# Two cross attentions with a new layout: padded dimension-by-token queries and keys, fp32 scores on four row tiles, the maximum carried as a query row

## The chip, the cores and the metric

The kernel runs as one program on the 8 NeuronCores of one Trainium2 chip. Cores 2b and 2b+1 share batch element b. The metric is device time in microseconds of the slowest core; a span is the time from the first to the last instruction of one core. Engines: PE is the matrix engine (PEld its weight loads), DVE, ACT and POOL are the vector, scalar and GpSimd engines, SP issues the DMAs.

## The reference

A two-layer decoder on a stream x of 4 x 256 tokens x 128 channels, with a context of 4 x 256 tokens x 96 channels. The six stages are called A to F in the kernel. The two that change are B and E:

```python
x = x + L0_attn(norm(x))           # A: windowed self attention
x = x + L0_xattn(norm(x), ctx)     # B: 8 heads of 16, 256 queries, 256 keys
x = x + L0_ffn(norm(x))            # C: 16 experts, 2 chosen, and a shared one
x = x + L1_attn(norm(x))           # D: retention, 16 heads of 8
x = x + L1_xattn(norm(x), ctx)     # E: 16 heads of 8; scores clipped to +-10000
x = x + L1_ffn(norm(x))            # F: 8 experts, 2 chosen

# both cross attentions
q = x @ Wq + bq;  k = y @ Wk + bk;  v = y @ Wv + bv
attn = softmax(q @ k.T * dh ** -0.5)      # per head, over the 256 keys
out = (attn @ v) @ Wo + bo
```

Everything is fp32. The scores of B and E have large biases in the keys, so the kernel computes them to fp32 accuracy and subtracts each row's maximum before the exponential.

## The kernel before

Each core computes stages A to D for all 256 tokens of its batch element and then E and F for its own 128 tokens. The order of the work is written out by hand: `PLAN` is one list of step names such as `B.s1`, and each engine walks through that list and executes the steps it has a function for. Engines meet through semaphores only. `busy` steps are idle matmuls (128x512 bf16, line 552); `A.busy.7.10` is ten of them into bank 7.

A cross attention before the change has these steps.

- **Keys.** PE projects the context to tokens by channels (`kv`, L566). DVE adds the bias (L1092). To get fp32 accuracy out of bf16 matmuls, each number is split into three bf16 parts: ACT casts (L900), POOL subtracts (L443, L450). The six products that matter stand side by side in a stack `k_st`; PE transposes the stack (`kt`, L583) and ACT copies it out as `kT_st` (L928). For E this is done early, partly in stage C.
- **Queries.** PE projects each tile of 128 tokens (L590), DVE adds the bias (L1107), DVE, ACT and POOL split (L1117 to L1126, L900, L460 to L469), PE transposes (L607), ACT and DVE copy (L937, L940, L1137).
- **Maxima.** Scores with the queries on partitions (`s1`, L638), four groups of two banks; DVE takes the negated maximum over 256 keys for four head-tiles at a time, 1024 columns (`mx`, L1152). In B the first two groups are the first query tile and the last two the second; in E they are half of the heads each.
- **Turned maxima.** The maxima are split into two (B) or three (E) bf16 parts on POOL for the first half (L480 to L491) and on DVE for the second (L1163 to L1174), transposed (`mt`, L618) and copied (L946, L1143).
- **Scores for the exponential.** Eight units of 512 columns with the keys on partitions (`s2`, L659), to which a selector matmul adds the maxima (`s2m`, L670). ACT applies exp to each unit (`p`, L950), in E DVE clips it (`pc`, L1179).
- **Values.** Per unit, 4 matmuls on column tiles of 32 for the sums (`den`) and 4 for the values (`pv`), both at L681. DVE takes the reciprocal (`on`, L1185) and multiplies (L1189); PE projects (`y`, L701); DVE adds the residual (L1081). Then the norm of the next stage follows: statistics and moments on DVE, root on POOL (L426), scaling on DVE, a transpose on PE, a copy.

Retention D, which does not change, already uses row tiles: its scores (L839) are four fp32 matmuls of 32 rows x 512 columns to four banks for each tile of 128 tokens, and DVE or ACT reads 1024 columns of the result.

```python
for g in range(QUADS):
    r = slice(32 * g, 32 * g + 32)
    last = mm(ps[:, 4 * k + g, :], kTd[r, k * P:(k + 1) * P], qTd[r, k].rearrange("p a l -> p (a l)"),
              start=True, stop=True)
```

## Time and profile before

| | us |
|---|---|
| median of 3 runs | 104.95 |
| lowest and highest | 104.35, 111.96 |
| the profiled execution's own time | 104.22 |
| its span, slowest core (3) | 102.4 |
| spans of the 8 cores | 101.3 to 102.4 |

| engine | busy us | share | instructions |
|---|---|---|---|
| PE | 88.3 | 86% | 847 |
| PEld | 57.2 | 56% | 847 |
| DVE | 63.4 | 62% | 193 |
| ACT | 36.2 | 35% | 85 |
| POOL | 22.0 | 21% | 56 |

The profiled execution is one of its own, 104.22 us, of which 102.4 us are the span. The busy share of PE contains 27.2 us of idle matmuls (98 of them). A matmul on fp32 data appears as two instructions (two passes), so one matmul of the program counts twice. The chain that ended last lies 61% on PE, 22% on DVE and 6% on POOL.

### The profile page before, as it was taken

To read this page: it belongs to the slowest core of one execution; us is meant where nothing else is said; L and a number is where in the kernel's file an instruction comes from. 1 tells how busy PE (TensorE), PEld (TensorE's weight loads), DVE (VectorE), ACT (ScalarE), POOL (GpSimd) and SP (SyncE) were. 2 spreads that over 40 slices of the span, in tenths; PEclk is the share of its full clock that TensorE was granted. 3 is DMA by queue.
4 is the path that set the end of the run, shared out by engine and by line. 5 is a ranking of instruction groups with operands and counts; after the bars stand their busy time and mean duration, and the time that the engine had idled before them with its cause. 6 is when DMAs were issued, how large, how long until landed. Compare 5 with 4: busy or idle time off the path is not lost.

```text
span 102.4 us, 2171 instructions; the slowest of 8 cores (101.3 to 102.4 us)
## 1 busy us (share of the span) xinstructions
PE 88.3 (86%) x847; PEld 57.2 (56%) x847; DVE 63.4 (62%) x193; ACT 36.2 (35%) x85; POOL 22.0 (21%) x56
## 2 busy tenths in 40 slices
PE   5989977788999788999999699968897999998390
PEld 2359735365867537986884444533344577637170
DVE  1525985749704754798965489764549955546801
ACT  5117587536659212763110143000320458001320
POOL 7700256502100630040003107123002100020500
PEclk9999999999999999999999999999999999999965
DMA  3999999920000000000000000000000000000000
GB/s 70 154 229 211 312 285 318 346 82 0 0 6 0 0 0 6 0 3 0 0 0 0 0 0 6 3 0 0 3 0 6 0 0 6 0 0 6 0 0 26
DMA packets 1675, 5.33 MB, mean 52 GB/s; under 512 B 320, under 2 KB 928, under 8 KB 1536
## 3 DMA queue, kind: packets, MB, share of 16 engines
q1 hardware_dynamic: 1664, 5.18, 18.6%
q8 instruction: 7, 0.11, 0.4%
q14 instruction: 4, 0.03, 0.1%
HBM read 5.12 MB, written 0.07 MB: 51 GB/s over the span
## 4 chain that ended last, share of the span: by engine, by line
PE 61%; DVE 22%; POOL 6%; issue 4%; ACT 4%; DVEq 0%; POOLq 0%
PE ps L552 13%; PE ps L753 8%; PE ps L681 7%; PE ps L670 5%; DVE nmx L1152 5%; PE ps L791 4%; POOL rstd L426 3%; PE ps L659 3%; PE ps L861 2%; PE ps L799 2%; PE ps L545 2%; PE ps L638 2%; DVE xn L1067 2%; PE ps L701 2%; DVE pA L1296 1%
## 5 line engine op out<-in xcount | busy, mean ns | idle before, releaser
L552 PE MATMUL ps<-idle_in 128*128 128x512 bf16 x98 | 27.2, 407 | 1.2 <-DVE idle_in L1386 1.2
L552 PEld LDWEIGHTS ps<-idle_in 128*128 128x128 bf16 x98 | 9.3, 104 | 10.7 <-issue 3.4
L426 POOL TENSOR_TENSOR rstd<-mv,neghalf 128x1 f32<-128x1 f32 x10 | 5.4, 552 | 25.2 <-DVE mv L1063 25.2
L950 ACT ACTIVATE pT<-ps 128x512 f32<-128x512 f32 x16 | 9.0, 598 | 3.8 <-PE ps L670 3.3
L889 ACT COPY xnT<-ps 128x128 f32<-128x128 f32 x6 | 1.6, 265 | 24.0 <-PE ps L545 24.0
L1152 DVE TENSOR_REDUCE nmx<-ps 128x4 f32<-128x1024 f32 x8 | 9.2, 1218 | 1.3 <-PE ps L638 1.3
L753 PE MATMUL ps<-xnT,pack 128*128 128x256 f32 x36 | 9.2, 390 | 0.0
L753 PEld LDWEIGHTS ps<-xnT,pack 128*128 128x128 f32 x36 | 6.4, 190 | 0.9 <-issue 0.2
L968 ACT ACTIVATE th<-ps 128x256 f32<-128x256 f32 x9 | 3.3, 384 | 7.3 <-PE ps L753 6.9
L670 PE MATMUL ps<-shiftT,head_sel 128*128 128x128 bf16 x64 | 5.6, 220 | 0.0
L791 PE MATMUL ps<-pack,hT 128*128 128x128 f32 x36 | 5.1, 283 | 0.0
L670 PEld LDWEIGHTS ps<-shiftT,head_sel 128*128 128x128 bf16 x64 | 3.7, 97 | 2.5 <-issue 2.4
L791 PEld LDWEIGHTS ps<-pack,hT 128*128 128x128 f32 x36 | 4.7, 191 | 0.6 <-DVE hT L1253 0.2
L1236 DVE SCALAR_TENSOR_TENSOR ga<-th,ps 128x256 f32<-128x256 f32 x9 | 3.8, 418 | 2.0 <-ACT th L968 1.9
L545 PE MATMUL ps<-pack,xn 128*128 128x128 f32 x10 | 3.2, 322 | 1.8 <-DVE xn L1067 1.7
L1185 DVE RECIPROCAL rden<-ps 128x128 f32<-128x128 f32 x3 | 2.9, 952 | 3.0 <-PE ps L681 3.0
L701 PE MATMUL ps<-pack,oT 128*128 128x128 f32 x12 | 2.6, 313 | 2.0 <-DVE oT L1375 0.7
L1179 DVE TENSOR_SCALAR pT<-pT 128x512 f32<-128x512 f32 x8 | 3.3, 423 | 1.5 <-ACT pT L950 1.4
L545 PEld LDWEIGHTS ps<-pack,xn 128*128 128x128 f32 x10 | 1.6, 157 | 4.4 <-DVE xn L1067 4.4
L1241 DVE SCALAR_TENSOR_TENSOR hT<-ga,ps 128x256 f32<-128x256 f32 x9 | 3.8, 418 | 0.1
L1322 DVE TENSOR_TENSOR scm<-ps,pack 128x1024 f32<-128x1024 f32 x3 | 3.5, 1218 | 0.4 <-PE ps L839 0.4
L701 PEld LDWEIGHTS ps<-pack,oT 128*128 128x128 f32 x12 | 1.7, 188 | 3.4 <-DVE oT L1189 1.4
(209 smaller groups left out, 163.1 us busy)
## 6 DMA issues: line engine op xcount, KB each, us to landing
pack<-pack_dram SPq DMA_DIRECT2D x1, 1736.0 KB, 13.5
pack<-pack_dram SPq DMA_DIRECT2D x1, 897.0 KB, 15.7
pack<-pack_dram SPq DMA_DIRECT2D x1, 772.0 KB, 16.8
rows_sb<-rows_dram SPq DMA_DIRECT2D x1, 576.0 KB, 7.0
pack<-pack_dram SPq DMA_DIRECT2D x1, 321.5 KB, 2.9
pack<-pack_dram SPq DMA_DIRECT2D x2, 128.0 KB, 11.4
wctx_sb<-wctx_dram SPq DMA_DIRECT2D x1, 192.0 KB, 5.5
xin<-x_dram SPq DMA_DIRECT2D x1, 128.0 KB, 2.4
```

Source lines behind the costliest of these rows:

```text
L426: G.tensor_tensor(rstd[:, k:k + 1], mv[:, k, 1:2], neghalf[:, 0:1], ALU.pow).then_inc(sem("rs"), 1)
L545: tr(ps[:, T_BANK[stage][k], 0:P], xn[:, k, :], ident).then_inc(sem(f"xt{k}"), 1)
L552: mm(ps[:, bank, :], idle_in[:, 0:P], idle_in[:, :], start=True, stop=True)
L670: last = mm(ps[:, U_BANK[k], g * P:(g + 1) * P], head_sel[:, 2 * g + j % 2, :], shiftT[:, u, :], start=False, stop=True, skip_group_check= ...
L681: last = mm(ps[32 * g:32 * g + 32, banks[stage][u], 0:P], lhs(HEADS[stage] // QUADS * g + j, j, t), pT[:, k, g * P:(g + 1) * P], start=(k ...
L701: mm(ps[:, Y_BANK[stage][k], 0:DM], oT[:, k * P:(k + 1) * P], W[f"{stage.lower()}_wo"], start=True, stop=True).then_inc(sem("y"), 1)
L753: last = mm(ps[:, k % 4, n * SEQ:(n + 1) * SEQ], lhs, xnT[:, :], start=True, stop=True)
L791: last = mm(ps[:, 7, t * DM:(t + 1) * DM], hT[:, k, t * P:(t + 1) * P], w, start=(k == 0 and t == 0), stop=(k == BLOCKS), skip_group_check ...
L950: A(pT[:, k, :], ps[:, U_BANK[k], :], ACT.Exp, scale=(DM // HEADS[stage]) ** -0.5).then_inc(sem("p"), 1)
L1152: V.tensor_reduce(o, pair(2 * w, SEQ), AX.X, ALU.max, negate=True).then_inc(sem("mx"), 1)
L1236: V.scalar_tensor_tensor(ga[:, k % 2], th[:, k % 3], 1.0, ps[:, k % 4, 0:SEQ], ALU.add, ALU.mult).then_inc(sem("ga"), 1)
L1241: V.scalar_tensor_tensor(hT[:, k], ga[:, k % 2], 0.5, ps[:, k % 4, SEQ:2 * SEQ], ALU.mult, ALU.mult).then_inc(sem("h"), 1)
```

## The change

Queries and keys of B and E are projected straight into channel-by-token form, with the weights' columns placed so that every head has its own 32 rows (B) or 16 rows (E) of two 128-row tiles; the rows between are padding with zero weights. The host also sets one padding row of each head's key bias to 1. Scores are fp32 matmuls of 32 rows, four row tiles into four banks. Nothing is split into parts.

- `kp` (PE) projects the keys, ACT adds the bias per partition (`kz`). For E, POOL makes two masked copies `kE` (`kx`), one for each head of a row tile, which serve the maxima only.
- `q` (PE) projects to `Q_BANK`; ACT, and in B also DVE, copy with the bias (`qzA`, `qzV`).
- DVE writes the negated maxima into the column of `shift` that belongs to the row of ones. A transposing fp32 matmul of `shift` is added onto the projected queries, which are still in PSUM (`mt`); ACT (first half) and DVE (second half) copy the result as `qS` (`qdA`, `qdV`). The scores for the exponential then come out already shifted. In E a `clamp` step (`cl`) stands between.
- Units for exp and clip are 1024 columns, 4 per stage in place of 8 of 512; a `den` or `pv` step is 8 matmuls in place of 4.
- The identity matrix travels with x in the first DMA (128 to 192 KB) and no longer with pack1; the bias rows are 5 in place of 9; the key weights in `wctx` are 256 columns each in place of 128.
- The idle matmuls at the start are 9 in place of 10, and two steps of 2 stand in C where the transposes of E's keys were.

```diff
-                for n in range(8):
-                    T, t = 4 * k + n // NT, n % NT
-                    at = (8 * t + T) * P
-                    last = tr(o[0:r, n, :], k_st[stage][:, at:at + r], ident_bf[:, :])
-                last.then_inc(sem("kt", stage), 1)
...
+                for T in range(2):
+                    last = mm(ps[:, KP_BANK[stage], T * SEQ:(T + 1) * SEQ], W[f"{stage.lower()}_wk"][:, T * P:(T + 1) * P], ctx_in[:, :],
+                              start=True, stop=True)
+                last.then_inc(sem("kp"), 1)
...
             def scores_max(stage, k):
+                r, gs = ((0, (0, 1, 2, 3)), (1, (0, 1)), (1, (2, 3)))[k]
...
+                elif k == 1:
+                    pe.wait_ge(sem("qzA"), due("qzA", stage))
+                else:
+                    pe.wait_ge(sem("mx"), due("mx", stage, 1))
+                for T in range(2 if stage == "B" else 1):
+                    for g in gs:
+                        if stage == "B":
+                            last = mm(ps[:, S1_BANK["B"][r][g], T * SEQ:(T + 1) * SEQ], qC["B"][row_tile(g), T, r * P:(r + 1) * P],
+                                      kC["B"][row_tile(g), T, :], start=True, stop=True)
+                        else:
+                            last = mm(ps[:, S1_BANK["E"][r][g], :], qC["E"][row_tile(g), r, :],
+                                      kE[row_tile(g), r].rearrange("p a n -> p (a n)"), start=True, stop=True)
+                last.then_inc(sem("s1"), 1)
...
+            def shift_queries(stage, k):
+                    pe.wait_ge(sem("mx"), due("mx", "B", 2 * (k + 1)))
+                    for T in range(2):
+                        last = mm(ps[:, Q_BANK["B"][T], k * P:(k + 1) * P], shift["B"][:, k, T, :], ident,
+                                  start=False, stop=True, skip_group_check=True)
...
             def scores_exp(stage, k):
+                if r == 0:
+                    pe.wait_ge(sem("qdA"), due("qdA", stage))
+                    pe.wait_ge(sem("mx"), due("mx", stage, 3))
+                else:
+                    pe.wait_ge(sem("mx"), due("mx", stage))
+                    pe.wait_ge(sem("qdV"), due("qdV", stage))
+                    pe.wait_ge(sem("p"), due("p", stage, 1))
+                for t in range(NT):
+                    for T in range(2 if stage == "B" else 1):
+                        for g in range(QUADS):
+                            bank = S2_BANK[stage][2 * r + g // 2][g % 2]
+                            if stage == "B":
+                                last = mm(ps[:, bank, (2 * t + T) * P:(2 * t + T + 1) * P], kC["B"][row_tile(g), T, t * P:(t + 1) * P],
+                                          qS["B"][row_tile(g), T, r * P:(r + 1) * P], start=True, stop=True)
...
-                A(pT[:, k, :], ps[:, U_BANK[k], :], ACT.Exp, scale=(DM // HEADS[stage]) ** -0.5).then_inc(sem("p"), 1)
+                A(pT[:, 2 * k:2 * k + 2, :], two_banks(*S2_BANK[stage][k]), ACT.Exp, scale=(DM // HEADS[stage]) ** -0.5).then_inc(sem("p"), 1)
...
+            def clamp(stage, k):
+                v = shift["E"][:, k].rearrange("p (h c) -> p h c", c=16)[:, :, DE]
+                V.tensor_scalar(v, v, -CLAMP / DE ** -0.5, (CLAMP - TINY) / DE ** -0.5, ALU.max, ALU.min).then_inc(sem("cl"), 1)
```

The plan moves steps on PE and DVE. PE in attention B, from the transposed input to the first values, before (`q_st` are the stacked queries, `shiftT` the turned maxima; a count is that of matmuls):

```order
L590 MATMUL ps<-pack,xnT 128x128
L552 MATMUL ps<-idle_in 128x512 x6
L607 MATMUL ps<-ident_bf,q_st 96x128 x8
L552 MATMUL ps<-idle_in 128x512 x2
L638 MATMUL ps<-kT_st_B,qT_st 128x256 x4
L607 MATMUL ps<-ident_bf,q_st 96x128 x8
L638 MATMUL ps<-kT_st_B,qT_st 128x256 x4
L552 MATMUL ps<-idle_in 128x512 x2
L659 MATMUL ps<-qT_st,kT_st_B 128x128 x8
L638 MATMUL ps<-kT_st_B,qT_st 128x256 x8
L618 MATMUL ps<-ident_bf,shifts 16x128
```

and now (line numbers of the changed kernel; `qC` and `kC` are the padded queries and keys, `qS` the shifted queries):

```order
L499 MATMUL ps<-xnT,pack 128x256 x2
L468 MATMUL ps<-idle_in 128x512 x2
L527 MATMUL ps<-kC_B,qC_B 128x256 x16
L540 MATMUL ps<-first,shift_B 128x128 x2
L468 MATMUL ps<-idle_in 128x512 x2
L565 MATMUL ps<-qS_B,kC_B 128x128 x16
L540 MATMUL ps<-first,shift_B 128x128 x2
L586 MATMUL ps<-pT,ones_b 32x128 x8
L565 MATMUL ps<-qS_B,kC_B 128x128 x16
```

The two transposes of queries (L607) are gone, all score matmuls of the maxima stand in a row, and each half of the scores for the exponential is one step of 16 matmuls behind its `mt`.

DVE in attention E, from the scaled norm to the reciprocal, before (`nmx` are the negated maxima, `nmr` the rest after a split):

```order
L1107 TENSOR_TENSOR zq<-ps,rows_sb 128x128
L1117 CAST q_st<-zq 128x16x8
L1120 TENSOR_TENSOR rq<-zq,q_st 128x128
L1123 CAST q_st<-rq 128x16x8
L1126 TENSOR_TENSOR q_st<-rq,q_st 128x16x8
L1137 COPY qT_st<-ps 112x4x128
L1152 TENSOR_REDUCE nmx<-ps 128x2x2 x4
L1163 TENSOR_SCALAR nmx<-nmx 128x4x2
L1166 CAST shifts<-nmx 128x8
L1170 TENSOR_TENSOR nmr<-nmx,shifts 128x4x2
L1172 CAST shifts<-nmr 128x8
L1174 TENSOR_TENSOR shifts<-nmr,shifts 128x8
```

and now:

```order
L1008 TENSOR_REDUCE shift_E<-ps 128x4 x2
L1014 TENSOR_SCALAR shift_E<-shift_E 128x8
L1008 TENSOR_REDUCE shift_E<-ps 128x4 x2
L1014 TENSOR_SCALAR shift_E<-shift_E 128x8
L992 SCALAR_TENSOR_TENSOR qS_E<-ps,pack 128x256
L1020 TENSOR_SCALAR pT<-pT 128x1024 x4
L1026 RECIPROCAL rden<-ps 128x128
```

Everything before the first reduction has left DVE, the clamp of the first half stands between the second and the third reduction, and the clips are 4 of 1024 columns where 8 of 512 stood.

## Rows read from the trace of the kernel before

**Rows 1.** The page: granted TensorE clock in 40 slices, in tenths.

```profile
PEclk9999999999999999999999999999999999999965
```

**Rows 2.** Timeline, attention B: start us, us, engine, line, operation, shapes, count [idle, releaser].

```profile
17.61 0.29 DVE L1072 COPY xnT<-ps 128x128 f32<-128x128 f32 x1 [0.42 <-PE ps L545]
...
22.59 4.62 DVE L1152 TENSOR_REDUCE nmx<-ps 128x4 f32<-128x1024 f32 x4 [0.71 <-PE ps L638]
...
26.75 2.06 ACT L950 ACTIVATE pT<-ps 128x512 f32<-128x512 f32 x4 [0.56 <-PE ps L670]
...
29.91 2.65 ACT L950 ACTIVATE pT<-ps 128x512 f32<-128x512 f32 x4 [1.09 <-PE ps L670]
...
35.99 0.29 DVE L1081 TENSOR_TENSOR xs<-ps,xr 128x128 f32<-128x128 f32 x1 [0.46 <-PE ps L701]
```

**Rows 3.** Timeline, attention E.

```profile
72.25 0.46 PE L590 MATMUL ps<-pack,xnT 128*128 128x128 f32 x2 [0.45 <-ACT xnT L889]
...
76.00 4.62 DVE L1152 TENSOR_REDUCE nmx<-ps 128x4 f32<-128x1024 f32 x4 [0.55 <-PE ps L638]
...
84.24 2.65 ACT L950 ACTIVATE pT<-ps 128x512 f32<-128x512 f32 x4 [1.07 <-PE ps L670]
...
87.90 0.96 DVE L1185 RECIPROCAL rden<-ps 128x128 f32<-128x128 f32 x1 [0.55 <-PE ps L681]
...
89.77 0.29 DVE L1081 TENSOR_TENSOR xh<-ps,xr 128x128 f32<-128x128 f32 x1 [0.58 <-PE ps L701]
```

**Rows 4.** Timeline, score matmuls of retention D, on four row tiles.

```profile
59.80 0.34 PEld L839 LDWEIGHTS ps<-qTd,kTd 32*128 32x128 f32 x8 [0.37 <-issue]
...
59.83 2.20 PE L839 MATMUL ps<-qTd,kTd 32*128 32x512 f32 x16 [0.21 <-DVE qTd L1310]
...
61.03 3.49 DVE L1322 TENSOR_TENSOR scm<-ps,pack 128x1024 f32<-128x1024 f32 x3 [0.35 <-PE ps L839]
```

**Rows 5.** Weight loads of line 839: count, ns min/median/max, first and last start, shapes.

```profile
L839 PEld LDWEIGHTS ps<-qTd,kTd x16: 181/182/184, 59.8 to 61.0; 32*128 32x128 f32 x16
```

**Rows 6.** Groups by shape: line, engine, operation, shapes, count | busy us, mean ns.

```profile
L1280 DVE TENSOR_SCALAR qT<-ps,pack 128x256 f32<-128x256 f32 x1 | 0.5, 486 | 0.9 <-PE ps L709 0.9
...
L1179 DVE TENSOR_SCALAR pT<-pT 128x512 f32<-128x512 f32 x8 | 3.3, 423 | 1.5 <-ACT pT L950 1.4
...
L1163 DVE TENSOR_SCALAR nmx<-nmx 128x8 f32<-128x8 f32 x1 | 0.2, 175 | 0.0
...
L1022 ACT COPY scm<-ps 128x1024 f32<-128x1024 f32 x1 | 1.0, 1012 | 0.6 <-PE ps L839 0.6
...
L995 ACT COPY pTA<-ps 128x128 f32<-128x128 f32 x3 | 0.8, 265 | 1.2 <-PE ps L725 1.1
```

**Rows 7.** Chain that ended last, in order of time: start us, us, line.

```profile
7.41 0.43 PE ps L710 x2
...
31.60 0.33 PE ps L670 x4
...
31.93 1.23 PE ps L681 x40
...
41.15 0.45 PE ps L583 x8
```

**Rows 8.** Timeline, stage A.

```profile
1.18 4.45 PE L552 MATMUL ps<-idle_in 128*128 128x512 bf16 x10 [1.18 <-DVE idle_in L1386]
...
10.11 0.72 POOL L437 TENSOR_TENSOR xr<-xin,rows_sb 128x256 f32<-128x256 f32 x1 [5.24 <-DMA rows_sb<-rows_dram]
...
10.15 0.77 DVE L1296 TENSOR_SCALAR pA<-pA,rsA,pack 128x128 f32<-128x128 f32 x1
...
11.03 0.35 DVE L1296 TENSOR_SCALAR pA<-pA,rsA,pack 128x128 f32<-128x128 f32 x1
```

**Rows 9.** Windows: stretch, us, busy (count) PE PEld DVE ACT POOL, PEclk, DMA.

```profile
94.00:97.00 3.00, 1.53 (x8) 0.72 (x6) 2.55 (x8) 0.83 (x2) 1.40 (x2) 1.00 0.00 0
...
97.00:100.20 3.20, 2.85 (x12) 2.18 (x12) 0.46 (x3) 0.72 (x2) 0.00 (x0) 0.67 0.00 0
```

More of the change, by code:

```diff
@@ new lines, in cross_lift @@
+                    dve.wait_ge(sem("kv"), due("kv", "E"))
+                    dve.wait_ge(sem(f"v{stage}_set"), 1)
+                at = (stage == "E") * SEQ
+                src = ps[:, 5, at:at + SEQ].rearrange("p (t h d) -> p t h d", t=NT, h=heads)
+                bias = row[f"{stage.lower()}_bv"].rearrange("p (h d) -> p h d", h=heads)
+                for t in range(NT):
+                    last = V.tensor_tensor(v_st[stage][:, t, k:heads:share, dh * k:dh * (k + 1)], src[:, t, k:heads:share, :],
+                                           bias[:, k:heads:share, :], ALU.add)
@@ L1427, with placed, column @@
     const = {n: v.astype(np.float32) for n, v in const.items()}
+    place_b = np.full((2, P), -1)
+    place_e = np.full((2, P), -1)
+    for T in range(2):
+        for g in range(QUADS):
+            place_b[T, 32 * g:32 * g + DB] = DB * (4 * (g % 2) + 2 * T + g // 2) + np.arange(DB)
+            for a_ in range(2):
+                place_e[T, 32 * g + 16 * a_:32 * g + 16 * a_ + DE] = DE * (4 * (2 * (g % 2) + a_) + 2 * T + g // 2) + np.arange(DE)
+    def placed(w, place, rest=0.0):
+        return np.where(place.reshape(-1) >= 0, w[..., np.maximum(place.reshape(-1), 0)], rest).astype(np.float32)
+    def column(b, place, rest=0.0):
+        return placed(b, place, rest).reshape(2, P).T
     def experts(w):
```

577 lines of the change are left out of this document (198 added, 379 removed).

## The prediction

> **What bounds the kernel now.** I read the page first. Its clock line [rows 1] is at full speed until the last two slices, so nearly all times below are times of an engine order, not of a slow clock. The chain that ended last lies 61% on PE and 22% on DVE, but a share over six different stages prices nothing, so I went to the timeline of the two stages that change and noted, for each, when its reductions start, when its exponentials start and end, and when its output is there.
>
> Attention B [rows 2]: the second tile of the transposed input is there at 17.90 (17.61 + 0.29). The four maxima start at 22.59, 4.7 us later; in between lie bias, splitting, transposing and copying of queries, one engine at a time. They take 4.62 together, 1.16 each. The first exponential starts at 26.75, the first four take 2.06. The last four start at 29.91 and take 2.65: ACT needs 0.52 each but they come every 0.68, because PE puts selector and value matmuls between them. The residual of the second tile starts at 35.99.
>
> Attention E [rows 3]: the query projection starts at 72.25, the maxima at 76.00, the last exponentials at 84.24 and end at 86.89, the reciprocal at 87.90, the residual at 89.77. So in both stages the chain is: preparation of queries, DVE's maxima, a hop over small operations, exponentials, sums. I take each against the new order.
>
> **Prices.** The central one is a group of fp32 scores on four row tiles. D's scores are that: the first four matmuls of 512 columns start at 59.83 and DVE reads them at 61.03, 1.2 us [rows 4]. The row holds 16 passes, eight per group of four matmuls. All groups of the change that carry all four row tiles hold exactly 512 columns per tile (2x256, 4x128, 1x512, 2x256), so I price each at **1.2**. Bounds: streaming alone is 0.85, twice the 0.43 that an fp32 matmul of 256 columns (two passes) takes on the chain with others behind it [rows 7]; above, see the first rival. One fp32 matmul of 128 columns is 0.46 from start to reader [rows 3], of which 0.21 (half of 0.43) is streaming and 0.25 latency; two are 0.7. ACT from PSUM is 0.27 for 128 columns and 1.01 for 1024, DVE with a scalar per partition 0.49 for 256 [rows 6]. A clip of 512 is 0.42 and of 8 columns 0.18 [rows 6], which makes about 0.5 ns a column and 0.7 for 1024 (not under 0.42, not over 0.85). Eight sum or value matmuls are 16 passes at 1.23/40 us, 0.5 [rows 7].
>
> **Attention B, new order.** Both query projections wait for both halves of xnT: 17.90, a hop of 0.1, 0.43 + 0.43 + 0.25 gives 19.1. DVE's copy 0.49: 19.6. Score group 1.2: maxima start at **20.8**, 1.8 earlier. The removed splitting, transposing and copying is that gain. The maxima themselves are untouched: they end at 22.0, 23.1, 24.3 and 25.4. The other two score steps (k = 1, 2) lie under them; the third waits for the first reduction at 22.0 and is needed at 24.3.
>
> First half: `mt` after the second maximum, 23.15 + 0.71; two ACT copies 0.55; 24.45, when the third maximum has just freed its banks too; score group 1.2 gives 25.65 for the first exponential against 26.75, gain 1.1. So this hop costs 2.5 where it was 1.8: two fp32 matmuls, two copies and a whole round of scores replace a small transpose, one copy and a selector matmul. 0.7 of the early gain is given back here. Two exponentials of 1024 take 2.03, as four of 512 did.
>
> Second half: `mt` is queued behind the scores, 25.6 + 0.7 = 26.3; DVE's two copies 0.6 = 26.9; then a sum step of 0.5, which stands ahead of the scores on PE, 27.45; scores 1.3 = 28.75; exponentials 2.03 = 30.8 (they were done at 32.56). Last sum step 0.5, projection 0.46: 31.75. As before, DVE does residual and statistics of the first tile ahead of the second reciprocal: 0.3 + 0.3 + 0.95 + 0.3 and hops give 33.7; projection 0.5: residual of the second tile at 34.2 against 35.99. I count **1.7**.
>
> Changes of tiling on PE: the four selector matmuls between value matmuls take 0.33 on the chain where streaming is 0.21 [rows 7], so a change costs about 0.1 when nothing waits for it. I added 0.1 once per half. The Trainium skill, TensorEngine Tiling (Array Packing), Key Properties, says that a change of tiling mode, not of tile, drains the engine. Priced as the whole latency of 0.25 in place of 0.1 it would add 0.15 at some four places on the path, 0.6 us in all; the row is for a change to and from full mode and I go by it.
>
> **Attention E.** 72.25 + 0.43 + 0.25 = 72.95; the first ACT copy 0.27 = 73.25; score group 1.2: maxima at **74.5**, 1.5 earlier. The second maximum ends at 76.8, clamp 0.2, `mt` 0.46, two ACT copies 0.55: 78.1. The clamp stands between the second and third maximum on DVE, so the third ends at 78.2, and the scores wait for it too: 79.45. Exponentials 2.03. Fourth maximum 79.35, clamp, `mt` 0.46, DVE copy 0.49: 80.6; the first exponential has just ended (80.5); scores 1.3: 81.9; exponentials: 83.95, where they ended at 86.89. Clip 0.7: 84.7. Sum step 0.5 + 0.25: reciprocal at 85.5 against 87.90. **2.4**. More than in B, since the five small POOL and DVE operations of a three-part split went and no second tile waits behind it.
>
> **Elsewhere.** Start: nine idle matmuls at 0.43 end 0.4 earlier than ten [rows 8]; the identity adds half to the first DMA, which may make the input up to 0.3 later, with xn ready 0.5 before PE needed it. 0.2, between 0 and 0.4. Sharing step in A: DVE's first scaling takes 0.77 and its like 0.35, and the long one lies beside POOL's 0.72 us operation that starts at 10.11, when the bias rows land [rows 8]. The rows are now 320 KB in place of 576 and land some tenths earlier (96 KB more of context weights stand ahead of them), so that overlap should mostly go: 0.3, between 0 and 0.4. POOL no longer has a key subtraction just ahead of the roots of B: 0.1. Cover: POOL's four masked copies of E's keys, some 0.7 each, lie at 17 to 20 beside DVE operations that read PSUM; they are needed 50 us later. C: two transposing steps of 0.45 [rows 7] become idle matmuls of 0.43, so PE's chain stays; ACT loses two copies of 1.01 there and `th` steps come sooner, counted as zero.
>
> Sum: 1.7 + 2.4 + 0.2 + 0.3 + 0.1 = 4.7. Against the profiled execution's own 104.22 (span 102.4 and 1.8 around it) that is **99.5**. The median of the three runs shown is 104.95, the lowest 104.35: the profiled execution stands at the lower end. 2% of 104.95, about what a measurement can tell from none, is reached below 102.85.
>
> **Rival 1, the weight loads don't hide.** A load for a row tile takes 0.18 [rows 5], and an fp32 pass of 128 columns streams in 0.11 (a quarter of 0.43), one of 256 in 0.21. In D the pass streams 512 columns, which hides a load easily. With short passes each may cost load and stream: B's maxima group 4 x (0.18 + 0.21) = 1.6 in place of 0.85, each of its two later groups 8 x (0.18 + 0.11) = 2.3, E's later two 1.6. Extra: 0.7 + 2.9 + 1.5 = 5.1, so 104.6, no change. For it: nothing in the trace streams so little per load on row tiles. Against: eight loads of D are issued within 0.34 us [rows 4], so loads of different tiles and of the second pass run beside the first pass. Chance 0.10; a half of it (102) is inside my range.
>
> **Rival 2, the clock, slower than before.** PE's work between the waits for DVE shrinks. In the tail PE is busy 1.53 of 3.0 us at full clock and then gets 0.67 on average [rows 9]: waiting there cost it its clock. If that happens in B, its matmuls on the path (projections, score groups, `mt`, sums: some 6 us) double, and E's some 4 us likewise: 99.5 + 10 = 109.5. It decides from about 7.5 us of doubled work (107.05). Against: in the new order PE's waits between groups in B and E are 0.4 to 0.7 us, no longer than now, and idle matmuls are kept in them. Chance 0.03.
>
> **Rival 3, more is gained.** ACT's relief in C lets `th`, gates and hidden steps run ahead, and PE's small waits there shrink by 1; with the score groups at 1.0 and the starts in full, some 2 more: 97.5. Chance 0.10. That the change doesn't do what it says (fewer steps, larger units) is excluded by the instruction order shown.
>
> **How the numbers follow.** Forecast 0.77, rivals 0.10, 0.03, 0.10. The forecast's own range is 98.2 to 101.5 (score groups 0.85 to 1.5, clip 0.42 to 0.85, drains, the start's ends). I extend it to 97.8 and 102.4. Faster: 0.77 + 0.10 and nearly nothing of rival 1, 0.87; same 0.10; slower 0.03.
>
> **What would show it.** Right: maxima start 2.9 us after xnT in B and 2.2 after the start of the projection in E, still 1.16 apart; the first exponential 4.8 after them; four exponentials of about 1.0 in each stage; eight matmuls of a group followed by their reader within 1.2; clips 0.7. Wrong: groups of 128 columns over 1.6 (rival 1); a clock line under 9 in the middle (rival 2); C shorter by over 0.5 (rival 3); or a DVE copy or clamp that comes late behind a maximum, the place at which I gave least slack.

## The result, and the profile after

The changed kernel takes **101.51 us** (median of 10 runs), the kernel before 104.69 (median of 10, taken beside it); the ratio is **0.969**, with a 95% interval of 0.9645 to 0.973. A second set of runs on another chip gave 101.20 against 104.64, ratio 0.9687 [0.9638, 0.9736]. Some executions of either kernel are longer because the cores of a die are granted a lower clock, as cores 2 and 3 were in the profiled execution of the changed kernel (0.81 from 52 us on); the ratios leave such executions out, and without them the medians are 101.18 against 104.35 and 101.20 against 104.49. So it is faster by 3.2 to 3.3 us where I had forecast 4.7 against the profiled execution (5.4 against the median first shown).

I read core 0 of that profile. Its page says:

```profile
PE 81.0 (82%) x759; PEld 52.5 (53%) x766; DVE 57.9 (59%) x171; ACT 27.3 (28%) x67; POOL 20.1 (20%) x45
PEclk9999999999999999999999999999999999999975
```

PE is at full clock to the tail, as in [rows 1]. The timeline of attention B on core 0 (start us, us, engine, line, operation, shapes, count, idle time before and its releaser):

```profile
17.36 0.29 DVE L951 COPY xnT<-ps 128x128 f32<-128x128 f32 x1 [0.23 <-PE ps L461]
17.80 1.10 PE L499 MATMUL ps<-xnT,pack 128*128 128x256 f32 x4 [0.47 <-DVE xnT L951]
19.01 0.48 DVE L985 TENSOR_SCALAR qC_B<-ps,pack 128x256 f32<-128x256 f32 x1 [1.16 <-PE ps L499]
19.70 2.00 PE L527 MATMUL ps<-kC_B,qC_B 32*128 32x256 f32 x24 [0.37 <-issue]
20.98 4.62 DVE L1008 TENSOR_REDUCE shift_B<-ps 128x4 f32<-128x1024 f32 x4 [1.48 <-PE ps L527]
23.48 0.68 PE L540 MATMUL ps<-first,shift_B 128*128 128x128 f32 x4
24.20 0.62 ACT L823 ACTIVATE qS_B<-ps,pack 128x128 f32<-128x128 f32 x2 [5.22 <-PE ps L540]
24.88 1.17 PE L565 MATMUL ps<-qS_B,kC_B 32*128 32x128 f32 x32 [0.28 <-ACT qS_B L823]
25.98 0.52 PEld L540 LDWEIGHTS ps<-first,shift_B 128*128 128x128 f32 x4
26.08 1.94 ACT L831 ACTIVATE pT<-ps 128x1024 f32<-128x1024 f32 x2 [1.26 <-PE ps L565]
29.27 1.94 ACT L831 ACTIVATE pT<-ps 128x1024 f32<-128x1024 f32 x2 [1.25 <-PE ps L565]
32.77 0.29 DVE L936 BATCH_NORM_STATS2 stats<-xs 128x6 f32<-128x128 f32 x1
32.98 0.94 DVE L1026 RECIPROCAL rden<-ps 128x128 f32<-128x128 f32 x1
34.83 0.29 DVE L960 TENSOR_TENSOR xs<-ps,xr 128x128 f32<-128x128 f32 x1 [0.47 <-PE ps L606]
```

Against [rows 2]: from the second copy of xnT to the maxima 3.62 us instead of 4.98; from there to the first exponential 5.10 instead of 4.16; between the two pairs of exponentials 3.19 instead of 3.16; from there to the residual of the second tile 5.56 instead of 6.08. The price of a score group is read from its start to its reader: L565 starts at 24.88 and its reader at 26.08, 1.20; L527 starts at 19.70 and its reader at 20.98, 1.28.

Attention E on the same core, against [rows 3]:

```profile
70.93 0.68 PE L503 MATMUL ps<-xnT,pack 128*128 128x128 f32 x4 [0.45 <-ACT xnT L793]
73.39 2.36 DVE L1008 TENSOR_REDUCE shift_E<-ps 128x4 f32<-128x1024 f32 x2 [3.28 <-PE ps L530]
76.60 0.81 ACT L825 ACTIVATE qS_E<-ps,pack 128x128 f32<-128x128 f32 x2 [4.32 <-PE ps L546]
77.46 1.15 PE L568 MATMUL ps<-qS_E,kC_E 32*128 32x256 f32 x16 [0.25 <-ACT qS_E L825]
78.64 1.94 ACT L831 ACTIVATE pT<-ps 128x1024 f32<-128x1024 f32 x2 [1.23 <-PE ps L568]
79.69 0.69 DVE L1020 TENSOR_SCALAR pT<-pT 128x1024 f32<-128x1024 f32 x1
80.97 1.94 ACT L831 ACTIVATE pT<-ps 128x1024 f32<-128x1024 f32 x2 [0.40 <-PE ps L568]
84.40 0.96 DVE L1026 RECIPROCAL rden<-ps 128x128 f32<-128x128 f32 x1 [0.77 <-PE ps L586]
86.30 0.29 DVE L960 TENSOR_TENSOR xh<-ps,xr 128x128 f32<-128x128 f32 x1 [0.60 <-PE ps L606]
```

One part of the change is missing from the list above and bears on the clock below: many idle matmuls went. In the two plans B had 17 and now has 8, E had 31 and now has 18 (98 and 79 in all). From the copy of xnT in E to the first exponential, idle matmuls alone, core 0 of the kernel before and then of the changed one (stretch, length, busy time and count of PE and PEld, PEclk, DMA share, GB/s):

```profile
71.72:80.88 9.16, 4.94 (x19) 1.67 (x20) 1.00 0.01 3
70.53:78.64 8.11, 1.40 (x5) 0.49 (x5) 1.00 0.00 1
```

With all its matmuls PE was busy for 7.83 us of the first stretch and 6.51 of the second, 85% and 80%.

The intervals of a stage repeat from core to core while the clock is full, within 0.02 us in B and 0.07 in E, so the gain can be booked by stage. Medians over the eight cores of the kernel before, and of the changed one:

| stretch | before | after | gained | forecast |
|---|---|---|---|---|
| start to the second copy of xnT in B | 17.68 | 17.20 | 0.48 | 0.6 |
| B, from there to the second residual | 18.38 | 17.47 | 0.91 | 1.7 |
| C and D, to the copy of xnT in E | 35.85 | 35.70 | 0.15 | 0 |
| E, to its residual | 17.93 | 15.77 | 2.16 | 2.4 |

Sum 3.7. From E's residual to the end it is 11.77 before and 11.75 in the second set's profile of the changed kernel, so nothing is gained there. Over the timed runs of the second set the median core went from 101.83 to 98.10, also 3.7. But what counts is the slowest core. It stood 0.77 above the median core before, and 1.12 now; and the time beyond the slowest core's span went from 1.79 to 1.97. These two take back 0.5, and 3.2 are left. For the 0.35 of the slowest core the second set's profile shows a likely cause, below.

### The profile page after: what moved, and what is told of

It reads as the page before. It is cut to its first block, busy times and chain, and to the rows that moved or that the text cites. A ratio compares the mean times of both kernels' runs of the same rounds, so it can differ in the third digit from the quotient of the medians.

```text
span 102.3 us, 1957 instructions; the slowest of 8 cores (97.9 to 102.3 us)
## 1 busy us (share of the span) xinstructions
PE 88.2 (86%) x766; PEld 56.0 (55%) x766; DVE 57.6 (56%) x171; ACT 27.4 (27%) x67; POOL 20.5 (20%) x45
## 4 chain that ended last, share of the span: by engine, by line
PE 67%; DVE 14%; ACT 4%; issue 4%; POOL 4%; DMA 3%; POOLq 1%; DVEq 0%
PE ps L658 9%; PE ps L468 8%; PE ps L586 8%; PE ps L695 5%; POOL rstd L387 3%; DMA first<-x_dram 3%; PE ps L606 3%; PE ps L568 3%; PE ps L530 3%; PE ps L765 3%; PE ps L527 2%; PE ps L565 2%; PE ps L461 2%; PE ps L661 2%; DVE xn L946 2%
## 5 line engine op out<-in xcount | busy, mean ns | idle before, releaser
L468 PE MATMUL ps<-idle_in 128*128 128x512 bf16 x79 | 25.2, 448 | 1.2 <-DVE idle_in L1227 1.2
L468 PEld LDWEIGHTS ps<-idle_in 128*128 128x128 bf16 x79 | 8.5, 112 | 9.5 <-issue 6.8
L831 ACT ACTIVATE pT<-ps 128x1024 f32<-128x1024 f32 x8 | 7.8, 1023 | 4.5 <-PE ps L565 2.5
L1008 DVE TENSOR_REDUCE shift_E<-ps 128x4 f32<-128x1024 f32 x4 | 4.7, 1220 | 3.6 <-PE ps L530 3.6
L1008 DVE TENSOR_REDUCE shift_B<-ps 128x4 f32<-128x1024 f32 x4 | 4.6, 1219 | 1.5 <-PE ps L527 1.5
L461 PE MATMUL ps<-first,xn 128*128 128x128 f32 x10 | 3.5, 353 | 1.3 <-DVE xn L946 1.3
L461 PEld LDWEIGHTS ps<-first,xn 128*128 128x128 f32 x10 | 1.5, 149 | 5.2 <-DVE xn L946 5.1
L530 PE MATMUL ps<-kE,qC_E 32*128 32x512 f32 x16 | 3.7, 736 | 0.4 <-DVE shift_E L1008 0.4
L1094 DVE TENSOR_TENSOR hT<-hT,ps 128x256 f32<-128x256 f32 x8 | 3.3, 418 | 1.2 <-PE ps L683 1.1
L527 PE MATMUL ps<-kC_B,qC_B 32*128 32x256 f32 x32 | 3.1, 393 | 0.9 <-DVE shift_B L1008 0.6
```

Source lines behind the costliest of these rows:

```text
L461: tr(ps[:, T_BANK[stage][k], 0:P], xn[:, k, :], ident).then_inc(sem(f"xt{k}"), 1)
L468: mm(ps[:, bank, :], idle_in[:, 0:P], idle_in[:, :], start=True, stop=True)
L527: last = mm(ps[:, S1_BANK["B"][r][g], T * SEQ:(T + 1) * SEQ], qC["B"][row_tile(g), T, r * P:(r + 1) * P], kC["B"][row_tile(g), T, :], star ...
L530: last = mm(ps[:, S1_BANK["E"][r][g], :], qC["E"][row_tile(g), r, :], kE[row_tile(g), r].rearrange("p a n -> p (a n)"), start=True, stop=True)
L831: A(pT[:, 2 * k:2 * k + 2, :], two_banks(*S2_BANK[stage][k]), ACT.Exp, scale=(DM // HEADS[stage]) ** -0.5).then_inc(sem("p"), 1)
L1008: V.tensor_reduce(o, scores, AX.X, ALU.max, negate=True).then_inc(sem("mx"), 1)
```

## The experiments

The stages' medians named below are over the eight cores of each profiled execution.

### Where in B the missing 0.8 us is

**The sum step behind the second score group.** In the order of PE and DVE (rows of the plan), one step is moved:

```diff
- B.qdV B.p B.den B.s2 B.p B.pv
+ B.qdV B.p B.s2 B.den B.p B.pv
```

> The changed kernel, but in B the first sum step stands behind the second score group on PE. In the trace of the changed kernel that score group is ready at 27.4 (DVE's copies end at 27.34) and starts at 28.06 because the sum step of 16 passes stands ahead of it. Theory (B's loss against the prediction is partly this order): the third exponential comes 0.5 us earlier and the whole kernel is 0.4 to 0.5 us faster (ratio to before 0.964). Rival (the value matmuls behind it are PE's backlog, so it only moves): the last sum step and all behind it stay, ratio unchanged at 0.969.

Measured: 100.99 us, ratio 0.967 [0.9627, 0.9719]. The second pair of exponentials came 2.55 after the first instead of 3.18, 0.63 earlier; the residual then came 6.01 after it instead of 5.57. Of 0.63 gained, 0.2 arrived, as the rival said; the interval of the ratio holds both sides. PE had a backlog: the sum and value steps, 0.44 us each back to back, all still had to be done, and the last sum step starts at 31.37 on core 0 in both kernels; as B began 0.19 later here, that is 0.2 earlier and not 0.6. The step ahead of the scores mostly moved the wait.

**The second tile's values ahead of the first tile's residual.** DVE worked off residual and statistics of tile 0 (32.45 to 33.06 on core 0) before the second reciprocal at 32.98, and PE's last value step followed the first projection.

```diff
- B.clear B.y B.sum C.stats B.pv B.on B.on B.sel
+ B.clear B.y B.pv B.on B.on B.sum C.stats B.sel
```

> The changed kernel, but in B DVE takes the second reciprocal and product ahead of the first tile's residual and statistics. In the trace the last sum step is done at 31.9 and the second reciprocal starts at 32.98, behind a residual of 0.29 that waited for the projection at 32.45 and statistics of 0.29. Theory (end of B is DVE's order): the second projection comes 0.6 to 1.0 us earlier; residual, statistics of tile 0 then come after it, so 0.5 us of it arrives (ratio 0.964). Rival (the first tile's norm becomes the late one): at most 0.2 us.

Measured: **99.67 us**, ratio 0.954 [0.9497, 0.9585], an interval wholly below that of the changed kernel. The timeline of core 7, DVE:

```profile
30.48 0.96 DVE L1026 RECIPROCAL rden<-ps 128x128 f32<-128x128 f32 x1 [2.97 <-PE ps L586]
32.23 0.96 DVE L1026 RECIPROCAL rden<-ps 128x128 f32<-128x128 f32 x1 [0.47 <-PE ps L586]
```

Now 1.75 lie between the reciprocals instead of 2.67, and the second waits only for PE. B took 16.73 us instead of 17.47: 0.73 gained, nearly what my forecast missed in B, though for another reason than the hops that I had left out: I had priced this order of DVE as it stood. In the kernel before, DVE's small work for tile 0 cost little there, as the last sum step ended (33.94) only 0.2 us before the reciprocal started (core 3):

```profile
33.51 0.43 PE L681 MATMUL ps<-pT,ones_b 128*32 128x128 f32 x8
34.15 0.94 DVE L1185 RECIPROCAL rden<-ps 128x128 f32<-128x128 f32 x1
```

In the changed kernel that step ends at 31.99 (31.37 and 0.62) and the reciprocal starts at 32.98, 1.0 later: the sums come earlier, and DVE's work has come onto the path.

The whole gained more than the 0.5 us that I had expected, 1.5 against the changed kernel's 101.20. The median core of the timed runs went from 98.10 to 97.18 (0.9), and the slowest stood 0.5 above it instead of 1.12. So 0.6 of the 1.5 lies in the slowest core's distance, and not in B's length: in these six executions no core had a mean clock of 0.973 or less, as some cores of the changed kernel had (the section on the clock). Whether that comes of the edit or of chance is open.

### The start

**POOL's residual bias behind the roots' input.** POOL adds the bias to the residual as soon as the rows are in; in stage A it lies at 9.98 to 10.70 beside DVE's scaling. Here it waits until the last step of the sharing in A ("pn"), or the normalized tiles in B and E ("xn"), are done:

```diff
+                later = "pn" if stage == "A" else "xn"
+                pool.wait_ge(sem(later), due(later, stage))
```

> The changed kernel, but POOL's residual bias waits until DVE has scaled the norm (B, E) or the window's probabilities (A). Theory (a scaling that runs beside a POOL operation takes twice as long: 0.74 beside one against 0.35 in B, 0.47 in E, 0.50 in A): A gains 0.1 to 0.15, B 0.4, E 0.1, together 0.6 us, ratio 0.963, and the second scaling of B measures 0.35. Rival (its length has another cause, its data are late): it stays at 0.74 and so does the time.

Measured: 100.55 us (101.02 over all six executions), ratio 0.959 [0.9519, 0.9659]. The copy of xnT in B came at 16.71 instead of 17.20 (17.11 in the profile of the second set). Most of this is not the overlap that I had priced, but its like in B, which both kernels have. DVE's second scaling there, of core 0 in the changed kernel and then here:

```profile
16.20 0.74 DVE L946 TENSOR_SCALAR xn<-xs,mv,rstd 128x128 f32<-128x128 f32 x1 [0.17 <-POOL rstd L387]
15.60 0.35 DVE L948 TENSOR_SCALAR xn<-xs,mv,rstd 128x128 f32<-128x128 f32 x1 [0.17 <-POOL rstd L387]
```

That is 0.39 on every core, as expected. In stage A the three scalings took 0.38 us more than three times 0.35 before (median over the cores), 0.17 and 0.12 in the two profiles of the changed kernel, and nothing here. So of the overlap in A the change had already removed 0.21 to 0.26, near the 0.3 of the forecast, and on three cores of the first profile and four of the second it was gone.

**The identity in a transfer of its own.**

```diff
-            sp.dma_start(first[:, :, :].rearrange("p t d -> p (t d)"), x)
+            sp.dma_start(first[:, 0:NT, :].rearrange("p t d -> p (t d)"), x)
+            sp.dma_start(first[:, NT, :], eye)
```

> The identity, which the changed kernel brings in one transfer with x, is brought by a transfer of its own behind x's; the first transpose and ScalarE's first use wait for that one. Theory (the transfer of x and identity together lands later than x alone: first statistics at a median of 3.6 us against 3.0 in the kernel before): the first statistics start 0.3 to 0.6 us earlier, the first transposes, which wait for the rest of the normalization, follow, and the median of the cores has its end 0.2 to 0.5 us earlier: ratio to the kernel before 0.964 to 0.967 instead of 0.9687. Rival (the first copy of normalized x transposed stood at 6.34 in the changed kernel and 6.41 before, so what stage A waits for is another transfer or root chain): statistics earlier, the start of B unmoved, ratio 0.968 to 0.971.

Measured: 100.82 us, ratio 0.964 [0.9608, 0.9679], which overlaps the changed kernel's. First statistics at 2.93 instead of 3.39 to 3.62 in the changed kernel and 3.03 before, so the transfer with half as much again does land 0.4 to 0.6 later. But B's xnT stood at 17.03 against 17.11 and 17.20, and the median core of the timed runs at 98.18 against 98.10. By these the rival held, that the delay is mostly hidden by what stage A waits for behind it, though the ratio itself lies where the theory had it. The difference from the changed kernel is in the slowest core, which stood 0.62 above the median one.

### What the new groups and the exponentials cost

**All scores on one row tile.** Every score matmul takes operands of row tile 0 (`row_tile(0)` in place of `row_tile(g)`).

> All score matmuls of the two cross attentions, those for the maxima and those of scores and maxima, take their operands from row tile 0 alone instead of one of four by the group of heads, so what is computed is the first of every four heads' scores four times. The same number of matmuls with the same columns, one after another on one row tile. Theory (four row tiles work at once, and the weight loads lie beside them): each group of eight fp32 matmuls by 256 columns, 1.17 to 1.28 us in the changed kernel, takes eight times about 0.43 = 3.4 us, so four groups of this kind that wait for each other's banks or stand in the chain (one ahead of the maxima, one behind the mask of the maximum, in each of B and E) cost 2.1 us each: 8 us or more slower than the changed kernel, 109 to 114 us. Rival (the groups are short because 32-row matmuls are cheap, not because they overlap): groups within 20% of 1.2 us, time within 1 us of the changed kernel.

Measured in one execution: 146.2 us, 45 more, where I had expected 8 to 13. The groups are serial, which is the theory's half that held: on core 0 the first reduction waited from 19.24 to 23.03, 3.8 us instead of 1.28. What goes beyond my 8 to 13 I put down to the clock. The windows of core 0 (stretch, length, then busy time and count of PE, PEld, DVE, ACT and POOL, PEclk, DMA share, GB/s):

```profile
21.00:23.00 2.00, 2.00 (x11) 1.69 (x11) 0.00 (x0) 0.00 (x0) 0.00 (x0) 1.00 0.00 0
25.00:27.00 2.00, 2.00 (x6) 1.53 (x6) 1.52 (x2) 0.00 (x0) 0.00 (x0) 0.50 0.00 0
27.00:30.00 3.00, 3.00 (x10) 1.45 (x8) 1.23 (x1) 0.63 (x2) 0.00 (x0) 0.50 0.00 0
```

TensorE was busy in every microsecond of these windows and yet was granted half of its clock. A busy share of 1 did not keep the clock where the matmuls used 32 of the 128 rows. The two later score groups of E took 7.19 us each at 0.50; the first group of B, begun at full clock, had its reader after 3.8.

**Maxima over an eighth of the keys.**

```diff
-                V.tensor_reduce(o, scores, AX.X, ALU.max, negate=True)
+                V.tensor_reduce(o, scores[:, :, :, 0:32], AX.X, ALU.max, negate=True)
```

> The maxima of the cross attentions are taken over the first 32 of each query's keys instead of all 256 (part of the computation left out); all else is the changed kernel. It asks what stands between the score group and the first exponentials. Theory (VectorE's maxima lie on this chain, one pair before the first maximum row, the other beside it): a reduction over an eighth of the elements falls from 1.16 us apart to about 0.2, so the span from the first score group's end to the first exponentials falls by 1 to 1.2 us in both B and E, and by 1 us more behind the second: 2 to 4 us faster than the changed kernel, 97.5 to 99.5. Rival (the chain through POOL, the transposes, ScalarE's copies and their hops is what takes the time): less than 1 us faster.

The kernel then leaves out the other seven eighths. Measured in one execution: 98.1 us, 3.1 less than the changed kernel. From the first reduction to the first exponential 4.04 instead of 5.11 in B, 3.97 instead of 5.25 in E; the other intervals of the two stages stayed. This is less than the two maxima that stand ahead of `mt` give up. On core 0 in B they take 0.49 together instead of 2.3, yet `mt` starts 1.41 after the first instead of 2.50, when PE's last score step for the maxima is nearly done (it ends at 22.27):

```profile
20.79 0.49 DVE L1008 TENSOR_REDUCE shift_B<-ps 128x4 f32<-128x128 f32 x2 [1.48 <-PE ps L527]
22.20 0.71 PE L540 MATMUL ps<-first,shift_B 128*128 128x128 f32 x4
```

So maxima are worth at least 1.1 us on the path of B and 1.3 on that of E, until PE's own score steps set it. The rest of the hop, 2.6 us from `mt` to the first exponential in B, is transposing matmuls, ScalarE's copies and one score group.

**Exponentials of 512 columns.**

```diff
-                A(pT[:, 2 * k:2 * k + 2, :], two_banks(*S2_BANK[stage][k]), ACT.Exp, scale=(DM // HEADS[stage]) ** -0.5)
+                for n, bank in enumerate(S2_BANK[stage][k]):
+                    last = A(pT[:, 2 * k + n, :], ps[:, bank, :], ACT.Exp, scale=(DM // HEADS[stage]) ** -0.5)
```

> The changed kernel, but each 1024-column exponential over two banks as two of 512 columns (the second signals), eight more ScalarE instructions. It asks what the wide exponentials bring. A 1024-column one takes 1.01 us, a 512-column one by the half of that and a fixed part 0.55 to 0.6; theory (a fixed part of some 0.1 to 0.2 us each is saved by joining, and the first half's columns could not be used earlier as the signal stands at the second): each pair of exponentials 0.1 to 0.3 us longer, on the path in B and E, together 0.3 to 0.8 us slower than the changed kernel: ratio 0.972 to 0.977. Rival (the exponentials' length is hidden by sum and value matmuls or by VectorE): within 0.2 us, ratio 0.967 to 0.971.

Measured: 101.04 us, ratio 0.969 [0.9629, 0.9744], no difference from the changed kernel that can be told. B took 17.50 instead of 17.47, E 15.94 instead of 15.75: 0.2 in all. The rival held. Joining two exponentials into one is worth these 0.2, when the reader waits for the second half in any case; what units of 512 with a signal each would have cost in the new order was not run.

### The clock

The changed kernel itself, once more, beside the others:

> The changed kernel as it is, beside its variants on one chip. 0.969 of the time before, as in the first runs. In attention B the second query half should again start its exponentials 3.1 to 3.3 us after the first one does.

Measured: 101.20 us, ratio 0.9687 [0.9638, 0.9736]. In this profile three of eight cores (1, 3 and 4) fell below full clock in E. Core 3's clock line, and then its windows (columns as above):

```profile
PEclk9999999999999999999999999999999589999999
```

```profile
73.40:76.00 2.60, 1.84 (x8) 0.30 (x4) 2.57 (x4) 0.00 (x0) 0.00 (x0) 1.00 0.00 0
76.00:78.00 2.00, 1.89 (x9) 0.96 (x13) 2.00 (x2) 0.81 (x2) 0.00 (x0) 0.66 0.01 4
78.00:80.00 2.00, 2.00 (x18) 1.20 (x15) 0.40 (x2) 0.29 (x1) 0.00 (x0) 0.50 0.00 0
80.00:83.00 3.00, 2.81 (x57) 2.00 (x59) 1.83 (x3) 2.57 (x3) 0.00 (x0) 0.99 0.02 5
```

and the timeline of the score group in it:

```profile
77.59 2.09 PE L568 MATMUL ps<-qS_E,kC_E 32*128 32x256 f32 x16
79.71 1.94 ACT L831 ACTIVATE pT<-ps 128x1024 f32<-128x1024 f32 x2 [2.30 <-PE ps L568]
```

Ahead of the fall TensorE was busy in 1.84 of 2.60 us beside the maxima. The group takes 2.09 us instead of 1.15; from the first reduction to the first exponential these cores need 6.3 to 6.5 instead of 5.25. The granted clock is 0.50, the lower of the two levels (1.2 and 2.4 GHz), and is back at 0.99 in the window from 80 us. In the profiled execution of the kernel before the intervals of E agree within 0.02 us on all cores (4.97 to 4.99 from the first maximum to the first exponential), so no core has this.

The record has more cores than the profiled ones. Of the profiled cores at full clock up to E two had a mean clock of 0.973 or less, both with a fall in E and a long one in the tail, so such a mean marks some of the falls in E and not all. Over all recorded executions, on dies where all four cores were above 0.95, no core of 252 in the kernel before was that low, and 21 of 296 were in the changed kernel and its variants with the idle steps of E as they are (the one with tile 1's values first left out: none of 48).

**No idle matmuls in B and E.** The `busy` steps are taken out of both stages' orders (five of the eight places):

```diff
- B.busy.1.4 B.root B.aggr B.root
+ B.root B.aggr B.root
- B.mx B.mt B.busy.6.2 B.qdA
+ B.mx B.mt B.qdA
- D.sum E.busy.3.8 E.stats E.aggr E.root
+ D.sum E.stats E.aggr E.root
- E.xnT E.q E.busy.3.2 E.qzA
+ E.xnT E.q E.qzA
- E.cl E.mt E.busy.4.3 E.qdA
+ E.cl E.mt E.qdA
```

> Every idle matmul step of the two cross attentions (busy, ahead of and between the score groups) is taken out; the rest is the changed kernel. Theory (the clock): TensorE has little other work beside the maxima and the exponentials, and in stage E three of eight cores of the changed kernel's profile already fall to half of the clock (granted 0.50 beside the second and third score group, which then takes 2.09 us instead of 1.17). Without the idle matmuls all cores should show this in both stages: the score groups 2.1 to 2.5 us each at 0.50, maxima to first exponentials 6 us or more instead of 5.1 (B) and 5.25 (E), the kernel 1 to 3 us slower than the changed one (102.5 to 104.5, ratio to the kernel before 0.98 to 1.00). Rival (the idle matmuls cost their time and do nothing): no slice of B or E below 1.00, queries would even start as early or earlier, ratio 0.96 to 0.97 as for the changed kernel.

Measured: **112.8 us**, ratio 1.079 [1.0716, 1.0858], 11.6 us slower than the changed kernel; I had expected 1 to 3. All eight cores had a mean clock of 0.83 to 0.84. The clock line of the slowest core's page, and windows of core 0:

```profile
PEclk9999995555555799999999999999655555799999
```

```profile
14.00:16.00 2.00, 0.69 (x3) 0.14 (x1) 1.45 (x8) 1.07 (x3) 1.59 (x3) 1.00 0.97 318
16.00:17.00 1.00, 0.33 (x1) 0.14 (x1) 0.78 (x6) 0.03 (x1) 1.00 (x2) 1.00 0.93 302
18.00:19.00 1.00, 0.22 (x2) 0.01 (x1) 0.48 (x1) 0.30 (x1) 1.00 (x2) 0.64 0.71 274
21.00:23.00 2.00, 2.00 (x14) 1.45 (x10) 1.76 (x2) 0.00 (x0) 0.00 (x0) 0.50 0.01 4
23.00:26.00 3.00, 2.74 (x12) 1.62 (x10) 2.93 (x3) 0.22 (x1) 0.00 (x0) 0.50 0.02 5
30.00:35.00 5.00, 4.50 (x76) 3.83 (x80) 0.35 (x2) 1.89 (x3) 0.00 (x0) 0.50 0.01 3
```

The fall comes behind the thin stretch of the normalization, where TensorE was busy 1.02 of 3 us (14 to 17) and never waited longer than 1.03 us. With the score groups for the maxima TensorE is nearly full again (2.00 of 2.00, then 2.74 of 3.00), but the clock stays at 0.50 through all score groups of B. It comes back in the sum and value steps, 128 rows by 32 columns, of which two rows of core 0 show the change:

```profile
34.38 1.08 PE L586 MATMUL ps<-pT,ones_b 128*32 128x128 f32 x16
35.73 0.61 PE L586 MATMUL ps<-pT,ones_b 128*32 128x128 f32 x16
```

E goes the same way: 0.91 of 4.00 us busy from 72 to 76, then 0.50 from 78 to 92, back in its sum steps. So the idle matmuls that are left in B and E are not padding: together they decide 11.6 us. Which of the eight places matters most was not run.

**More idle matmuls in E.** Two steps are added beside its maxima:

```diff
- E.s1 E.mx E.s1 E.mx E.cl E.mt E.busy.4.3
+ E.s1 E.mx E.busy.1.2 E.s1 E.busy.3.2 E.mx E.cl E.mt E.busy.4.3
```

> Two idle matmul steps more in stage E: 2 of 1 unit behind the second and 2 of 3 units behind the third score group for the maxima, where TensorE waits for VectorE's maxima; the rest is the changed kernel. Theory (in E the clock falls because TensorE is idle beside the maxima; three of eight cores of the changed kernel's profile show it, each 1.1 to 1.25 us longer from the reduction to the first exponentials): no core shows a granted clock under 1.00 between the start of E and its second exponentials, and the slowest core, which is what counts, is 0.5 to 1.2 us shorter than in the changed kernel: ratio to the kernel before 0.957 to 0.964, against 0.9687. Rival (the fall does not depend on this idle time, or the idle matmuls stand in the way of the projection's transposes): the same cores or others still fall to 0.50, or the steps cost what they save: ratio 0.967 to 0.972.

Measured: 100.80 us, ratio 0.964 [0.9601, 0.9682]. No core of its profile falls in E (5.24 to 5.25 from reduction to exponential on all eight), the median core is unchanged (98.0) and the slowest stands 0.7 above it instead of 1.12. The direction is the theory's; the interval overlaps the changed kernel's, and its timed runs alone do not settle it. Counting profiled cores, without cores 2 and 3 of the first profile: the fall in E shows on 7 of 54 cores in six kernels whose E has the old idle steps (the changed kernel twice, the two of B's order, the bias, the identity and the exponentials of 512), and on none of 24 in the three that have the added ones. That alone could be chance: with the old steps three of the seven profiled executions show no fall either. The timed executions say more: cores at a mean clock of 0.973 or less, 21 of 296 with the old steps, are none of 152 with the added ones. But they are none of 48 also in the kernel with tile 1's values first, whose steps in E are the old ones. So the added steps probably help, and something else can do so too.

### The edits together

**Best.** Values of tile 1 first, the idle steps in E, and the bias behind the roots.

> Three edits to the changed kernel together: tile 1's values ahead of tile 0's residual sum at B's end (ratio 0.9541 alone), the two idle matmul steps more in E (0.9642 alone), and the roots of A, B and E ahead of POOL's residual bias (0.9589 alone). Theory (each takes another part of the chain: 0.7 us at B's end, the fall of the clock in E on some cores, 0.3 to 0.4 us at the starts): B's start at 16.7 instead of 17.2, B 16.7 us instead of 17.46, no slice of E under 1.00; 98.8 to 99.6 us, ratio 0.945 to 0.953. Rival (the first edit's gain already was mostly the clock in E, and the edits share it): ratio 0.953 to 0.957, no better than the first edit alone.

Measured: 99.73 us, ratio 0.955 [0.9517, 0.958]. By stage the edits add: B's xnT at 16.67, B 16.74, no fall of the clock in E. The time is that of the first edit alone (99.67 in another set of runs), above the 98.8 to 99.6 that I had expected and inside the rival's range. Two things show why. The first edit alone already had its slowest core only 0.5 above the median one, which left the idle steps little to save: I had probably counted the fall of the clock twice, as the rival says. And E lost something: 16.04 us instead of 15.75 on the median core, all of it behind the second pair of exponentials, where on all eight cores PE stands for 0.3 to 0.6 us near the last sum step without a wait that the trace shows, at full clock. Core 0 here, and then the same step in the next kernel:

```profile
81.69 0.96 PE L588 MATMUL ps<-pT,ones_e 128*32 128x128 f32 x16
82.38 0.43 PEld L588 LDWEIGHTS ps<-pT,ve 128*32 128x32 f32 x16 [0.32 <-issue]
```

```profile
81.57 0.64 PE L589 MATMUL ps<-pT,ones_e 128*32 128x128 f32 x16
```

Against the first edit's profile the start gives 0.45 us and C and D 0.13, E takes 0.29: 0.3 in all, and the median core of the timed runs went from 97.18 to 96.93. What makes PE stand there is open.

**Best, with the identity alone.**

> The three edits of e9_best and the identity in a transfer of its own. Theory: if the first transfer sets the start, 0.2 to 0.5 us faster than e9_best. Rival: within 0.2 us of it.

Measured: **99.39 us**, ratio 0.952 [0.949, 0.9552], the fastest kernel here, 5.0 us below the kernel before, but not told apart from the two others below 0.956. Statistics at 3.04, B's xnT at 16.30 against 16.67. With the bias out of the way the earlier input seems to reach B, where alone it did not; one profile of each is all that says so. Part of the gain is something else: the 0.3 us behind E's exponentials show on three cores here instead of eight.

## Why the prediction was right, and where it was not

The mechanism was right: both stages got shorter by the preparation of queries, and part was given back in the hop between maxima and exponentials. The time lies at the upper end of the forecast's own range (101.5), because the gain in B was priced too high and the slowest core moved away from the others.

- **Score group, 1.2.** Right: 1.17 to 1.28 in six groups. D's row [rows 4] was the same kind of work. Rival 1 (weight loads that don't hide) is out: the 32 loads, 0.18 us each, lie within 1.17 us.
- **Exponentials, clips, maxima.** 1.94 for two (2.03 forecast), 0.69 (0.7), 1.16 each. Right.
- **Changes of tiling.** On the path the maximum row's first load starts at 25.98, just before the group's modelled end at 26.05, and the next DVE copy at 26.73, 0.75 behind the load (0.7 forecast). The Trainium skill, TensorEngine Tiling (Array Packing), Key Properties, says that a change of tiling mode drains the engine. No whole latency of 0.25 shows on top at this change, but nothing here isolates a drain, so neither my 0.1 nor the 0.6 in all that I set against it is shown.
- **B, 1.7: wrong, 0.91.** My own times gave 1.8 (35.99 less 34.2), and the step that failed is the sum of its durations. Against my steps: xnT to maxima 0.4 later (hops of 0.15 and 0.2 around the copies, and 0.08 in the group); maxima to exponential 5.10 instead of 4.85 (two ACT copies 0.62 instead of 0.55, a hop of 0.18 before them, 0.06 in the group); 0.1 in each of the two stretches behind. Every step was a little short, all with one sign: I had summed durations and left out most hops between engines. That DVE's order, kept as it was, would now cost 0.73 I did not see either.
- **E, 2.4: near, 2.16, and in part by luck.** Maxima 2.46 after the start of the projection (2.25), exponential 5.25 after them (4.95): the ACT copies with scale and bias from SBUF take 0.40 each, 0.81 for two, where I had taken 0.27 each from a plain copy [rows 6]. These 0.5 too little were half made good by 0.3 too much behind: from the first exponential to the reciprocal it took 5.76, where I had 6.05.
- **Start and roots, 0.6: 0.48.** By stretches: 0.1 in the roots of B, as forecast; 0.21 to 0.26 of the 0.3 in A's scalings; and under 0.1 of the 0.2 at the start, where the identity cost 0.4 to 0.6 on the first transfer, mostly hidden (0.35 was gained there in the second set's profile).
- **C, 0.** 0.15 measured for C and D together. Rival 3 is out.
- **Rival 2, the clock.** Dismissed with 0.03 as a matter of 7.5 us or nothing. It came in small: on some cores, in E, 1.1 to 1.3 us. Its argument failed where I relied on it, that PE's waits are no longer than now and idle matmuls are kept in them. The longest wait of PE for a maximum in E is 0.56 us where it was 0.44, and from E's input to the first exponential only 1.40 us of idle matmuls were kept of 4.94. The scores also went from 96 rows (B) and 48 rows (E) of the array to row tiles of 32. Which of the two brings the fall in E is not shown: the kernel before was never run with fewer idle matmuls. The run with more of them in E speaks for the first, and the run on one row tile shows that the rows can matter. The runs without idle matmuls and on one row tile show how near the edge the kernel is (112.8 and 146.2).

## What to carry to other kernels

Where matmuls move to row tiles, look at what the engine does in that stretch, not only at its busy share: count the idle matmuls that a change takes away with the work they stood beside, and price those that are left by taking them out. When the front of a chain is shortened, look for small work of an earlier tile that another engine does in order ahead of the last step; here one changed position gave 0.7 us. Book hops: in B the three that I had left out ahead of the first exponential were 0.15 to 0.2 us each. And compare the slowest core with the median one: here the gain of the median core was 3.7 us, and 0.35 of it was lost to the slowest.

## What was not expected of the hardware

- The granted clock fell from 1.00 to 0.50 with TensorE busy in 2.00 of 2.00 us, stretch after stretch, where the matmuls took 32 rows on one tile; and without idle matmuls groups on four row tiles did not bring it back (2.00 of 2.00 and 2.74 of 3.00 us busy at 0.50), where it came back in the sum and value matmuls on 128 rows. That the number of rows decides is a reading of these two runs; no run changes it alone.
- In E of the changed kernel this struck 3 of 8 cores of one execution and none of the six cores at full clock of another, with the same program and timelines that agreed to 0.01 us up to then (the maxima start at 73.39 on core 3 of the one and core 0 of the other). On all seven profiled cores that fell, the clock fell 2.8 to 3.3 us after E's first reduction had started. What chooses the core is open.
- A transfer of x and identity (192 KB) put the first statistics at 3.4 to 3.6 us, one of x alone at 2.9 to 3.0.
- DVE's scaling of 128x128 took 0.74 us where it ran beside POOL's addition of 0.72 us, and 0.35 where that was moved behind it, on every core.
- ScalarE: 1024 columns of exponentials in one or in two instructions made 0.06 us difference from one pair's start to the next in E.
